# A spectral network on one core: V's DRAM layout, the queue of its first chunk's copies, and when the mixing weights are loaded

### What does this kernel compute?

```python
def _spectral_conv(x, w):
    x_ft = jnp.fft.rfft2(x, norm='ortho')
    out = jnp.einsum('bixy,ioxy->boxy', x_ft[:, :, :M1, :M2], w.astype(x_ft.dtype))
    out_ft = jnp.zeros((B, w.shape[1], H, W // 2 + 1), dtype=x_ft.dtype)
    out_ft = out_ft.at[:, :, :M1, :M2].set(out)
    return jnp.fft.irfft2(out_ft, s=(H, W), norm='ortho')
...
for sw, cw, cb in ((sw0, cw0, cb0), (sw1, cw1, cb1), (sw2, cw2, cb2), (sw3, cw3, cb3)):
    x1 = _spectral_conv(x, sw)
    x2 = jnp.einsum('bchw,oc->bohw', x, cw) + cb[None, :, None, None]
    x = _gelu(x1 + x2)
```

### What does the change do?

V lies in DRAM by ky and then by unit, so that the store of one ky's slot is one block of 256 KB, and the load of one unit has 20 pieces of 32 KB, where both were the other way about. The copies of the first unit into UT are issued from GpSimd, counted on semaphores of their own, and the first z stage waits for these alone. The next layer's mixing weights are loaded when SyncE has issued the load of unit 4. ScalarE waits for a slot on both kinds of transfer.

```diff
-    vd = nc.dram_tensor("vd", (UNITS, MODES, 16, 512), F32, kind="Internal").ap()
+    vd = nc.dram_tensor("vd", (MODES, UNITS, 16, 512), F32, kind="Internal").ap()
...
-                        slot = ky % V_SLOTS
-                        sp.dma_start(UT[4 * ky:4 * ky + 4, 0, :, :], VS[0:16, slot, :]).then_inc(vs_out[slot], 16)
-                        sp.dma_start(vd[:, ky, :, :], VS[:, slot, :]).then_inc(vs_out[slot], 16)
+                        sp.dma_start(vd[ky].rearrange("u x n -> (u x) n"), VS[:, ky % V_SLOTS, :]).then_inc(vs_out[ky % V_SLOTS], 16)
                 for slot in range(V_SLOTS):
-                    sp.wait_ge(vs_out[slot], (q * LAYERS + layer + 1) * (32 * MODES // V_SLOTS) + 32)
-                sp.sem_inc(first_in, 1)
-                sp.dma_start(UT[:, 1, :, :], vd[1].rearrange("k x n -> (k x) n")).then_inc(v_in[1], 16)
-                if layer + 1 < LAYERS:
-                    sp.wait_ge(mix_emptied, q * MIX_USES + 2 + MIX_AT[(layer, "mix", PAIRS - 1, 0)] + 1)
-                    load_weights(layer + 1)
+                    sp.wait_ge(vs_out[slot], (q * LAYERS + layer + 1) * (16 * MODES // V_SLOTS))
+                sp.dma_start(UT[:, 1, :, :], vd[:, 1]).then_inc(v_in[1], 16)
                 for u in range(UNITS + 2):
                     if 2 <= u + 1 < UNITS:
 
                         sp.wait_ge(z_filled, q * Z_USES + Z_AT[(layer, "z", u - 1, 3)] + 1)
-                        sp.dma_start(UT[:, (u + 1) % 2, :, :], vd[u + 1].rearrange("k x n -> (k x) n")).then_inc(v_in[(u + 1) % 2], 16)
+                        sp.dma_start(UT[:, (u + 1) % 2, :, :], vd[:, u + 1]).then_inc(v_in[(u + 1) % 2], 16)
+                    if u == 3 and layer + 1 < LAYERS:
+                        sp.wait_ge(mix_emptied, q * MIX_USES + 2 + MIX_AT[(layer, "mix", PAIRS - 1, 0)] + 1)
+                        load_weights(layer + 1)
...
+            for layer in range(LAYERS):
+                for ky in range(MODES):
+                    pool.wait_ge(h_emptied, q * H_USES + 2 + H_AT[(layer, "cols", ky // 2, 0)] + ky % 2 + 1)
+                    pool.sem_inc(pool_begun, 1)
+                    pool.dma_start(UT[4 * ky:4 * ky + 4, 0, :, :], VS[0:16, ky % V_SLOTS, :]).then_inc(first_out[ky % V_SLOTS], 16)
...
                     if a == 0 and b == 0:
-                        pe.wait_ge(first_in, q * LAYERS + layer + 1)
+                        for slot in range(V_SLOTS):
+                            pe.wait_ge(first_out[slot], (q * LAYERS + layer + 1) * (16 * MODES // V_SLOTS))
...
-                        act.wait_ge(vs_out[slot], (q * LAYERS + layer) * (32 * MODES // V_SLOTS) + 32 * ((2 * a + kyh) // V_SLOTS) + 32)
+                        if 2 * a + kyh >= V_SLOTS:
+                            for left in (vs_out[slot], first_out[slot]):
+                                act.wait_ge(left, (q * LAYERS + layer) * (16 * MODES // V_SLOTS) + 16 * ((2 * a + kyh) // V_SLOTS))
```

More of the change, by code:

```diff
@@ L190, in tower @@
     small_begun, high_made, x_split, coords_used = sem("small_begun"), sem("high_made"), sem("x_split"), sem("coords_used")
-    first_in = sem("first_in")
     v_in = [sem("v_in0"), sem("v_in1")]
     vs_out = [sem(f"vs_out{k}") for k in range(V_SLOTS)]
+    first_out = [sem(f"first_out{k}") for k in range(V_SLOTS)]
     u_out = [sem(f"u_out{r}") for r in range(4)]
+    pool_begun = sem("pool_begun")
     y_stored, y_free = sem("y_stored"), sem("y_free")
@@ L348, in _ @@
                         for r in range(4):
-                            pe.wait_ge(u_out[r], (q * FORWARD + layer) * (16 * UNITS) + 16)
+                            pe.wait_ge(u_out[r], (q * FORWARD + layer) * (16 * UNITS))
                     bank = claim()
@@ L442, in _ @@
                     act.wait_ge(rows_filled, q * ROWS_USES + ROWS_AT[stage] + 1)
-                    act.wait_ge(u_out[b], (q * FORWARD + layer) * (16 * UNITS) + 16 * a + 16)
+                    if a >= 1:
+                        act.wait_ge(u_out[b], (q * FORWARD + layer) * (16 * UNITS) + 16 * a)
                     act.activation(U[:, b, :], r_banks[ROWS_AT[stage] % 2][0:80, :], ACT.Copy).then_inc(rows_emptied, 1)
```

### Where does the old version spend its time?

One profiled execution on the slowest core, in us unless ns is written; L12 is line 12 of the kernel. 1 busy time (PEld: TensorE's weight loads), 2 busy tenths in 40 slices (PEclk: granted clock), 3 DMA queues, 4 the chain that ended last, 5 costly groups with the idle time before them and its releaser, 6 DMA issues. The chain is left out here.

```text
span 3447.7 us, 68673 instructions
## 1 busy us (share of the span) xinstructions
PE 2816.7 (82%) x26194; PEld 1767.0 (51%) x26194; DVE 1464.2 (42%) x2754; ACT 1109.9 (32%) x1772; POOL 86.1 (2%) x151
## 2 busy tenths in 40 slices
PE   6989797979797979797978897979788847676757
PEld 3647373536374735463736454646464425454444
DVE  2435262324353523242534332535343255665656
ACT  1323242523232425132424352324233423222222
POOL 0000000100000001000000010000000100000000
PEclk7899898968998989698989896989898978888888
DMA  5334343333344333433443334343433110000000
GB/s 132 92 93 125 104 110 97 73 94 97 94 120 115 101 91 79 104 86 101 112 118 98 93 78 105 85 119 97 119 89 94 33 44 1 6 0 6 0 3 3
DMA packets 130895, 277.00 MB, mean 80 GB/s; under 512 B 20400, under 2 KB 42432, under 8 KB 120848
## 3 DMA queue, kind: packets, MB, share of 16 engines
q1 hardware_dynamic: 126096, 270.56, 29.6%
q0 software_dynamic: 4480, 2.12, 0.3%
HBM read 113.23 MB, written 85.98 MB: 58 GB/s over the span
## 5 line engine op out<-in xcount | busy, mean ns | idle before, releaser
L439 ACT ACTIVATE X<-z_bank,conv_b 128x512 f32<-128x512 f32 x512 | 351.8, 687 | 861.1 <-PE z_bank L392 861.1
L392 PEld LDWEIGHTS z_bank<-pix_t,UT 80*128 80x128 f32 x4096 | 563.3, 203 | 90.9 <-issue 54.2
L392 PE MATMUL z_bank<-pix_t,UT 80*128 80x128 f32 x4096 | 591.2, 290 | 0.0
L499 DVE COPY XT<-p_bank 128x512 f32<-128x512 f32 x384 | 264.5, 691 | 499.7 <-PE p_bank L399 499.7
L390 PE MATMUL z_bank<-XS,conv_r 128*128 128x512 f32 x1152 | 380.6, 440 | 116.8 <-SPq L247 116.8
L477 DVE CAST XS<-X 128x512 fp32r<-128x512 f32 (+1 forms) x512 | 212.5, 415 | 452.5 <-ACT X L439 452.5
L404 PE MATMUL r_bank<-XT,rows_c 128*80 128x512 f32 x768 | 393.8, 600 | 2.0 <-DVE XT L499 2.0
L436 ACT ACTIVATE VS<-h_bank 128x512 f32<-128x512 f32 x320 | 187.0, 596 | 605.7 <-DMA vd<-VS 312.6
L375 PE MATMUL h_bank<-GT,cols_t 64*128 64x512 f32 x640 | 319.2, 720 | 56.0 <-ACT VS L436 47.8
L479 DVE TENSOR_TENSOR XS<-X,XS 128x512 fp32r<-128x512 f32 (+1 forms) x512 | 352.7, 689 | 17.5
L390 PEld LDWEIGHTS z_bank<-XS,conv_r 128*128 128x128 f32 x1152 | 196.1, 197 | 245.8 <-SPq L247 135.2
(11 more groups left out here) (176 smaller groups left out, 2132.5 us busy)
## 6 DMA issues: line engine op xcount, KB each, us to landing
vd<-VS SPq DMA_DIRECT2D x320, 256.0 KB
UT<-vd SPq DMA_DIRECT2D x112, 640.0 KB, 5.9
T<-U SPq DMA_DIRECT2D x384, 160.0 KB
W<-in_spec_w SPq DMA_DIRECT2D x128, 200.0 KB, 6.9
UT<-VS SPq DMA_DIRECT2D x320, 32.0 KB
XP<-in_x_pix SPq DMA_DIRECT2D x4, 1024.0 KB, 5.5
X<-in_x_planes SPq DMA_DIRECT2D x16, 256.0 KB, 9.5
tok<-Y POOLq DMA_DIRECT2D x128, 8.0 KB, 1.9
```

The costliest lines, as they stand in the source:

```text
L392: mm = pe.matmul(zb[:, 128 * r:128 * r + 128], UT[:, a % 2, r, 128 * b:128 * b + 128], pix_t[:, :], start=False, stop=(r == 3))
L439: act.activation(X[:, b, 4 * a:4 * a + 4, :], z_banks[Z_AT[stage] % 2][:, :].rearrange("p (r w) -> p r w", r=4), ACT.Gelu, bias=conv_b[:, ...
L499: copy = dve.tensor_copy(XT[:, a % 2, :, 128 * b:128 * b + 128], bank[:, :].rearrange("p (r n) -> p r n", r=4))
```

### How fast was the old version?

| | before |
|---|---|
| median of the timed runs | 3450.28 us |
| profiled execution, its own time | 3449.4 us |
| its span in the trace | 3447.7 us |
| TensorE (PE) busy | 2816.7 us, 82% |
| VectorE (DVE) busy | 1464.2 us, 42% |
| ScalarE (ACT) busy | 1109.9 us, 32% |
| GpSimd (POOL) busy | 86.1 us, 2% |
| granted TensorE clock, mean | 0.872 |

### Faster or slower?

Change in run time: -3.2%.

| | before | after |
|---|---|---|
| median of the timed runs | 3451.47 us | 3341.57 us |
| profiled execution, its own time | 3449.4 us | 3336.05 us |
| its span in the trace | 3447.7 us | 3334.4 us |
| PE busy | 2816.7 us | 2736.6 us |
| GpSimd busy | 86.1 us | 267.5 us |

The kernel is faster by 3.2%: the ratio is 0.9682, with a 95% interval of 0.9642 to 0.9721. (The 3451.47 us are the runs of before that were made beside it; elsewhere a run is held against its own.)

A forecast was written before the change was run, and what follows sets the result against it. The prediction took V's slots and the wait for V to land before z as the bound. Slots, landing and clock less the weights' charge gave 10.5 us x 16 = 168 us, so 3282 us, range 3215 to 3365.

The forecast's parts named there:

- What bounds the seam between the evictions of V and z: End of V to z: ACT waits 294.1 us for slots, PE waits 147.3 us over 15 layers for V to land.
- Slots, 4 us a layer: V evictions: half the issues on SP and a contiguous store free slots sooner, winning 4 of up to 6 us lost.
- Last eviction to z, 5.5 us a layer, through GpSimd: Before z: GpSimd issues the small copies and z waits for these alone, 3 us where 8.5 were, 5.5 saved.
- Clock, 2 us a layer: Start of z: PE begins with less idle and so less time at half clock, 2 us saved.
- Unit 1's load hides behind unit 0: Early z: the second unit's load is issued after z begins but hides behind unit 0's four stages, over 11 us.
- The weights, 1 us a layer: z part: weights moved behind unit 4's load put some 1.6 MB ahead of stores of U, charged 1 us a layer.
- The strongest way to the other side: Slots and unit loads: slow GpSimd issue or strided read costs 224 us against 168 won, about 3506 us; slower: 0.04.

### Why the direction and the range were right, and which terms were not

The kernel went from 3451.47 us to 3341.57 us. The main cause is the layout of V: stored by ky as one block, a slot's store ran 16 packets at a time in place of 8. With the layout alone the kernel took 3271.28 us against 3449.91 us. The later load of the weights gave back about half as much: with it alone put back the changed kernel took 3248.43 us in place of 3341.57 us. That the sum, 168 us won and 3282 us, came within 60 us of the result is in part luck, as its wrong terms stand on both sides.

- **What bounds the seam between the evictions of V and z.** The prediction said that the four slots and the wait for the landing of V bound it. So it was: ACT's wait for slots fell from 294.1 us to 32.0 us, and the evictions ended at the upper clock.
- **Slots, 4 us a layer.** It was 8.0 us (603.2 to 475.0 us in 16 layers). The prediction named half the issues on SyncE and the contiguous store together. With the issues halved and the layout as it was, the evictions took 597.0 us; with the layout alone 466.7 us. So it was the store's new shape, and its width is what the packet records show: 16 at a time, 0.088 us each on average, where there were 8 at 0.109 us. The same shape also cut the time to issue the store (mean 0.44 us with the layout alone, 0.87 us with only the copies moved to GpSimd) and made it one block in DRAM; no run has one of the three without the others. The prediction did not see the width: it capped the term by the idle of one layer's last 16 us and counted nothing of the 22 us ahead of them.
- **Last eviction to z, 5.5 us a layer, through GpSimd.** It was 3.5 us (133.9 to 78.1 us; 4.9 us a layer are left where 3 were expected), and not through GpSimd: the layout alone had 73.1 us with z still waiting for all of V, and GpSimd's copies alone 114.5 us. The copies landed 3.2 us after their issue (median), where the prediction took 1.9 us from a row of 8 KB transfers for those of 32 KB, and in the timeline they came 1.8 us after all of V. The DMA rows of the kernel after (KB of one, median us from issue to landing):

```profile
vd<-VS SPq DMA_DIRECT2D x320, 256.0 KB, 2.7
...
UT<-VS POOLq DMA_DIRECT2D x320, 32.0 KB, 3.2
```

GpSimd's part is still worth 23 us (3271.28 against 3248.43 us, both with early weights). The traces put 20.2 us in the z parts and 11.2 us ahead of the evictions, and most of it stays open. TensorE's wait for the loads of units is 6.0 us against 0.5 us: with z waiting for all of V the load of unit 1 is issued as z starts, and with z waiting for GpSimd's copies it leaves 1.8 us ahead of z. But 12.4 of the 20.2 us fall to the first layers of the four quarters. In two of these, with the layout alone, unit 1 ran at a granted clock of 0.50 and took 21.2 us, where a third had 0.70 and 16.4 us. No run shows that this hangs on who issues the copies.

- **Clock, 2 us a layer, as z would begin with less time at half clock.** It did not come. PE is still idle for 5.5 us ahead of z, the clock was 0.62 in the 6 us behind that (before, 0.58 in the like stretch), and unit 0 took 200.4 us over all layers where it had taken 202.2.
- **Unit 1's load hides behind unit 0.** It does: unit 1 took 202.5 us before and 197.9 us after, over all layers.
- **The weights, 1 us a layer.** This is the term that failed most. It was 93 us in the 12 layers that load weights, 7.8 us each; the term charged 16 us in all. The prediction saw 1.6 MB ahead of the stores of U and charged next to nothing for it. U has four places, and each is free again when its store has landed. In the timeline of after (start, us, operation), third layer:

```profile
434.67 0.82 SPq L251 DMA_DIRECT2D UT<-vd  x1
435.60 5.50 SPq L220 DMA_DIRECT2D W<-in_spec_w  x8
441.21 6.73 SPq L262 DMA_DIRECT2D T<-U  x4
448.06 1.21 SPq L251 DMA_DIRECT2D UT<-vd  x1
...
456.22 0.59 ACT L448 ACTIVATE U<-r_bank 80x512 f32<-80x512 f32 x1 [7.87 <-DMA T<-U]
```

The first store behind the weights is issued at 441.21 and frees its place at 456.22, 15 us later, where four stages of z give it 11.6 us. What the prediction left out is the width of the transfers it counted in bytes, and it bears on the cost. With the stores of U spread over 80 partitions instead of 4 (the same bytes, to other places of T than the reference needs), 45 of the 79 us that the later load costs in the z parts came back; with the unit loads of the old layout, 16 wide, the late load cost 48 us instead of 93, though there SyncE also issued the copies of unit 0; in four pieces it still cost 59 us. How the cost splits between the order in the queue and the narrow transfers stays open.

The strongest way to the other side, unit loads made slow by the strided read, hardly happened by itself: with the layout alone each of units 3 to 7 took the same 197.7 us over 16 layers as before (197.9 us), and TensorE waited 6.0 us in all for units' loads, most of it right behind the early load of the weights. Nor did GpSimd's issue keep the slots full (32.0 us of waits in the changed kernel).

So the sum was 168 us against 110 us measured. By the stretches of the two traces, which differ by 113.3 us: slots and landing gave 184.0 us in place of 152 us, the 32 us of clock did not come, which just cancels that, 6.2 us were won ahead of the evictions, and the z parts lost 77.0 us where 16 us were charged for the weights. (The 93 us are more than the 77.0 us, as the later load also costs 9.7 us in the evictions and 7.9 us ahead of them, and z gained a little elsewhere. A layer takes 171 us on average and not 165 us, which no term uses.)

### What carries over to other kernels?

Before pricing a transfer by its bytes, count how many of its packets can run at once: from the packet records, or from the outermost dimensions of its two sides. The five transfers looked at here had most often as many packets under way as the largest number up to 16 that divides both (8 for 8 and 128 rows, 10 for 20 and 80, 4 for 4 and 80, 16 for 128 and 128 and for 320 and 80). A layout that widens a store may narrow the load of the same array, and here that loss hardly showed until a bulk load came on top (6.0 us of waits with the weights early). A bulk load that has slack of its own should be put where no short, paced transfers follow it in the queue: here the first 11 us of the z part, before any U is stored, are such a place, and the middle of it is not.

### What did the runs show of the hardware?

- The time that SyncE takes to issue a transfer follows its shape as well as its size. The store of 256 KB took 1.02 us (median) with 8 outer rows and 0.44 us with 128 while SyncE also issued the small copies, and 0.58 us and 0.32 us without them; the load of a unit, 640 KB, took 0.39 us with 320 outer rows and 0.82 us with 20.
- A copy of 32 KB from GpSimd's queue landed in 3.2 us (median) beside stores of 256 KB that landed in 2.7 us. A wait for the smallest transfer need not be the shortest wait.
- With the stores of U 80 rows wide (to other places of T than the reference needs), the wait for the last of them before the next forward transform fell from 106.2 us to 42.0 us over 12 layers: the width also bears on the latency of a transfer of 160 KB.
- The same work can take longer because the clock comes back later. In the first layer of a quarter TensorE was busy throughout units 0 and 1 and ran unit 0 at a granted clock of 0.50; unit 1 then took 16.2 us at a mean of 0.71 (changed kernel), 19.3 us at 0.58 (kernel before) or 21.2 us at 0.50 (layout alone), each in the first such layer.
